# Stack copies of two batches in every second turn, and another order of the first batch

**Profile.** One profiled execution on the slowest core, in us unless ns is written; L12 is line 12 of the kernel. 1 busy time (PEld: TensorE's weight loads), 2 busy tenths in 40 slices (PEclk: granted clock), 3 DMA queues, 4 the chain that ended last, 5 costly groups with the idle time before them and its releaser, 6 DMA issues.

```text
span 807.5 us, 14560 instructions
## 1 busy us (share of the span) xinstructions
PE 764.6 (95%) x4972; PEld 261.4 (32%) x4972; DVE 699.1 (87%) x1338; ACT 596.7 (74%) x801; POOL 379.8 (47%) x525
## 2 busy tenths in 40 slices
PE   6889999999999999989999999999999999999994
PEld 3222232233333333333333333323333323333232
DVE  3788999989999999987999999998999999999405
ACT  2425888777887878776788888787787888877880
POOL 6343495354745764554554763243534252423430
PEclk9966999999999999998999999999999999999998
DMA  4234313442202113442201102353201010111101
GB/s 113 39 45 55 78 32 48 67 94 34 66 1 71 38 35 55 66 89 40 62 8 48 36 28 52 50 101 41 55 1 49 8 36 22 29 29 28 36 1 27
DMA packets 49209, 36.66 MB, mean 45 GB/s; under 512 B 20344, under 2 KB 42624, under 8 KB 49136
## 3 DMA queue, kind: packets, MB, share of 16 engines
q1 hardware_dynamic: 48218, 35.24, 22.1%
q10 hardware_dynamic: 918, 0.49, 0.3%
HBM read 14.64 MB, written 2.40 MB: 21 GB/s over the span
## 4 chain that ended last, share of the span: by engine, by line
PE 80%; DVE 8%; ACT 4%; issue 4%; DMA 3%; POOL 0%; ACTq 0%; SPq 0%; DVEq 0%; POOLq 0%
PE ps_o L1250 27%; PE ps_m L1108 19%; PE ps_s L1124 15%; PE ps_s L1212 8%; DVE mx L985 6%; ACT prob L843 3%; PE ps_s L1186 2%; DMA den<-o_sb 1%; PE ps_s L1195 1%; PE ps_s L1023 1%; PE ps_m L1258 1%; PE ps_s L1015 1%; PE ps_m L1086 1%; PE ps_m L1052 1%; DVE x L908 1%
## 5 line engine op out<-in xcount | busy, mean ns | idle before, releaser
L985 DVE TENSOR_REDUCE mx<-ps_m 128x1 f32<-128x512 f32 x1024 | 636.9, 682 | 48.8 <-PE ps_m L1108 48.1
L843 ACT ACTIVATE prob<-ps_s 128x1024 f32<-128x1024 f32 x512 | 496.5, 1021 | 24.5 <-PE ps_s L1124 16.9
L1250 PE MATMUL ps_o<-prob,v_ring 128*32 128x512 f32 x2048 | 274.0, 607 | 0.1
L1108 PE MATMUL ps_m<-k_st,q_st 48*128 48x512 bf16 x1024 | 229.3, 393 | 17.0 <-DVE mx L985 15.9
L1124 PE MATMUL ps_s<-q_st,k_st 51*128 51x512 bf16 x1024 | 200.1, 387 | 7.2 <-DMA q_st<-ms_t 3.2
L1108 PEld LDWEIGHTS ps_m<-k_st,q_st 48*128 48x128 bf16 x1024 | 70.2, 93 | 291.5 <-DVE mx L985 242.0
L674 POOL TENSOR_TENSOR zm<-z_t,oh_bc 128x1024 f32<-128x1024 f32 x28 | 80.8, 2917 | 18.2 <-PE ps_s L1124 13.7
L829 ACT ACTIVATE e_sb<-ps_s 128x128 f32<-128x128 f32 x112 | 31.1, 278 | 71.9 <-PE ps_s L1212 70.8
L682 POOL TENSOR_TENSOR x<-x,e_sb 128x256 f32<-128x256 f32 x42 | 30.5, 727 | 112.0 <-ACT e_sb L829 109.8
L1212 PE MATMUL ps_s<-ew_t,zm 128*128 128x128 f32 x448 | 80.2, 302 | 1.2 <-POOL zm L674 1.2
L1124 PEld LDWEIGHTS ps_s<-q_st,k_st 51*128 51x128 bf16 x1024 | 50.2, 93 | 84.2 <-ACT prob L843 16.4
(11 more groups left out here) (131 smaller groups left out, 481.6 us busy)
## 6 DMA issues: line engine op xcount, KB each, us to landing
oh_bc<-max_rows SPq DMA_DIRECT2D x14, 512.0 KB, 3.9
q_st<-split_sb SPq DMA_DIRECT2D x96, 64.0 KB
k_st<-split_sb SPq DMA_DIRECT2D x48, 128.0 KB
rc<-rc SPq DMA_DIRECT2D x48, 64.0 KB, 2.0
xres<-in_L_attn_x SPq DMA_DIRECT2D x32, 64.0 KB, 2.3
out<-x SPq DMA_DIRECT2D x31, 64.0 KB, 2.1
a_raw<-o_sb SPq DMA_DIRECT2D x60, 32.0 KB
a_rden<-rden_t SPq DMA_DIRECT2D x15, 128.0 KB
```

What stands on the lines that cost most here:

```text
L843: nc.scalar.activation(prob[:, s % SLOTS, :, :].rearrange("p a q -> p (a q)"), src[:, :], ACT.Exp, scale=SCALE).then_inc(s_sfree, 1)
L985: nc.vector.tensor_reduce(mx[:, hq % 2, j, a, tile, half_k:half_k + 1], src[:, :], AX.X, ALU.max).then_inc(s_mfree, 1)
L1108: mm(to[:, :], q_st[rows, par, half, 2 * hg + a, tile * P:(tile + 1) * P], k_st[rows, par, 2 * hg + a, half_k * HALF:(half_k + 1) * HALF], ...
L1250: ins = mm(ps_o[i * CG:(i + 1) * CG, :], v_ring[:, g % 2, tile, i, :], prob[:, (v + i // 2) % SLOTS, i % 2, :], start=tile == 0, stop=tile ...
```

**Timings so far.**

| what | value |
|---|---|
| time, median of 3 runs | 811.73 us (809.65 to 812.07) |
| the profiled execution's time | 809.29 us |
| its span | 807.5 us |
| TensorE matmuls busy | 764.6 us (95%) |
| VectorE busy | 699.1 us (87%) |
| ScalarE busy | 596.7 us (74%) |
| GpSimd busy | 379.8 us (47%) |
| mean granted TensorE clock | 0.973 |

**Reference program.**

```python
x = x + attn(layernorm(x))      # q, k, v = layernorm(x) @ qkv_w.T + qkv_b; q, k rotated
                                # softmax(q @ k.T * 8**-0.5) @ v, then proj_w, proj_b
z = layernorm(x)
x = x + z + one_hot(argmax(z @ gate_w.T)) picked from (z @ expert_w[e].T)
```

**Patch.**

- The copies of a batch's stack start at turn 33 of the batch before and not at turn 76, and for batches 2 and 3 one goes out in every second turn. Batch 1 keeps turn 76 and one in every turn.
- The copies of the first half of the queries go first, then the keys, then the second half of the queries. The first copy waits for the first split of the batch alone; the first key copy waits for all four.
- VectorE's statistics of the next batch are made one tile in a turn, and its load is issued 14 turns earlier.
- The bias column is loaded by ScalarE's queue, and in the first batch the bias matmuls go ahead of the weights, the sine table behind the transposes; ScalarE makes the high part of the queries ahead of the late keys.

```diff
-    turns = {"load": (-90,), "stats": (-72, -70, -68, -66), ... "stack": (76,)}
+    turns = {"load": (-104,), "stats": (-97, -95, -91, -89, -85, -81, -75, -73, -65), ... "stack": (33,)}
...
-        LOAD_ORDER = [(qk, half, j, r) for qk, half in ((1, 0), (0, 0), (0, 1)) for j in range(PAIR) for r in range(len(Q_PARTS))]
+        LOAD_ORDER = [(qk, half, j, r) for qk, half in ((0, 0), (1, 0), (0, 1)) for j in range(PAIR) for r in range(len(Q_PARTS))]
...
-                        now = [t - turn_of("stack", b)]
+                        every = 2 if b > 1 else 1
+                        now = [(t - turn_of("stack", b)) // every] if (t - turn_of("stack", b)) % every == 0 else []
...
+                        if b and at == EACH:
+                            sp.wait_ge(s_lo, 4 * b)
                         if b and at == 0:
-                            sp.wait_ge(s_lo, 4 * b)
+                            sp.wait_ge(s_lo, 4 * b - 3)
                             sp.wait_ge(s_sfree, S_AT["scores", (b - 1) * BATCH_TURNS - 1 if b > 1 else QUAD_TURNS - 1] + 1)
                         load_stack(sp, b, at)
...
+            def tile_statistics(b, n):
+                if n == 0:
+                    dve.wait_ge(s_x, 32 * b)
+                    dve.wait_ge(s_mv, b * TPB)
+                    dve.wait_ge(s_xn, 2 * b)
+                if n < TPB:
+                    nc.vector.bn_stats(bn6[:, n, :], x_sb[:, n, :]).then_inc(s_bn, 1)
+                if n > 0:
+                    dve.wait_ge(s_bn, b * TPB + n)
+                    nc.vector.bn_aggr(mv[:, n - 1, :], bn6[:, n - 1, :]).then_inc(s_mv, 1)
...
 def score_ring():
+    yield "biases",
     yield "weights",
-    for n in range(2):
-        yield "table", n, 0
+    yield "table", 0, 0
     yield "xt", 0, 0
     yield "xt", 0, 1
-    yield "biases",
+    yield "table", 1, 0
     yield "late qk", 1
...
             high_first(0, 1)
+            high_first(1, 0)
             late_k()
-            high_first(1, 0)
```

More of the change, by code:

```diff
@@ L74, in turn_of @@
 def turn_of(work, b, n=0):
-    turns = {"load": (-90,), "stats": (-72, -70, -68, -66), "root": (-63,), "xn": (-57, -45), "xt": (-51, -39, -5, -3),
-             "qk": (-37, -35, -19, -7, 13, 25, 27, 29), "turned": (-34, -6, 26, 30), "rope": (-31, 1, 33, 43), "split": (-13, 7, 39, 51), "v": (45, 57, 59, 61), "stack": (76,)}
-    early = {("load", 0): 0, ("stats", 0): 4, ("stats", 1): 5, ("stats", 2): 7, ("stats", 3): 8, ("root", 0): 17, ("xn", 0): 18, ("xn", 1): 21,
+    turns = {"load": (-104,), "stats": (-97, -95, -91, -89, -85, -81, -75, -73, -65), "root": (-63,), "xn": (-57, -45), "xt": (-51, -39, -5, -3),
+             "qk": (-37, -35, -19, -7, 13, 25, 27, 29), "turned": (-34, -6, 26, 30), "rope": (-31, 1, 33, 43), "split": (-13, 7, 39, 51), "v": (45, 57, 59, 61), "stack": (33,)}
+    early = {("load", 0): 0, **{("stats", n): (4, 4, 5, 5, 7, 7, 8, 8, 9)[n] for n in range(TPB + 1)}, ("root", 0): 17, ("xn", 0): 18, ("xn", 1): 21,
              ("xt", 0): 23, ("xt", 1): 25, ("xt", 2): 29, ("xt", 3): 31, ("qk", 0): 27, ("qk", 1): 33, ("qk", 2): 37, ("qk", 3): 39, ("qk", 4): 47, ("qk", 5): 49,
              ("qk", 6): 53, ("qk", 7): 55, ("turned", 0): 34, ("turned", 1): 40, ("turned", 2): 50, ("turned", 3): 56, ("rope", 0): 37, ("split", 0): 41, ("rope", 1): 45,
-             ("split", 1): 48, ("rope", 2): 53, ("split", 2): 56, ("rope", 3): 60, ("split", 3): 64, ("v", 0): 57, ("v", 1): 59, ("v", 2): 61, ("v", 3): 63}
+             ("split", 1): 48, ("rope", 2): 53, ("split", 2): 56, ("rope", 3): 60, ("split", 3): 64, ("v", 0): 57, ("v", 1): 59, ("v", 2): 61, ("v", 3): 63, ("stack", 0): 76}
     if b == 1 and (work, n) in early:
@@ L338, in load_x0 @@
                 eng.dma_start(x_sb[c * BLOCK:(c + 1) * BLOCK, f * UT:(f + 1) * UT, :], x[0].rearrange("(r t c) d -> c r t d", r=BLOCK, c=2)[c, :, f * UT:(f + 1) * UT, :]).then_inc(s_x0[f], 16)
-        LOAD_ORDER = [(qk, half, j, r) for qk, half in ((1, 0), (0, 0), (0, 1)) for j in range(PAIR) for r in range(len(Q_PARTS))]
+        LOAD_ORDER = [(qk, half, j, r) for qk, half in ((0, 0), (1, 0), (0, 1)) for j in range(PAIR) for r in range(len(Q_PARTS))]
         EACH = PAIR * len(Q_PARTS)
         EARLY = EACH + EACH // 2
-        FIRST_ORDER = LOAD_ORDER[EACH:2 * EACH] + LOAD_ORDER[:EACH] + LOAD_ORDER[2 * EACH:]
         def load_stack(eng, b, n):
-            qk, half, j, r = LOAD_ORDER[n] if b else FIRST_ORDER[n]
+            qk, half, j, r = LOAD_ORDER[n]
             heads, rows = slice(j * ROW_TILE, (j + 1) * ROW_TILE), slice(j * ROW_TILE + r * HD, j * ROW_TILE + (r + 1) * HD)
@@ L369, in _ @@
             load_x0(sp, 1)
-            sp.dma_start(b_cols[:, :], qkv_b[0:2 * D].rearrange("(c p) -> p c", p=P), allow_slow_non_contiguous=True).then_inc(s_bqk, 16)
             sp.wait_ge(s_wqkv, 16)
-            sp.wait_ge(s_bqk, 16)
             sp.wait_ge(s_x0[0], 32)
@@ L688, in _ @@
             act.dma_start(ident_rot[:, :, :], ident_rot_c).then_inc(s_ident, 16)
+            act.dma_start(b_cols[:, :], qkv_b[0:2 * D].rearrange("(c p) -> p c", p=P), allow_slow_non_contiguous=True).then_inc(s_bqk, 16)
             for n, const in enumerate((cos_c, sin_c)):
@@ L709, in v_copy, with table_half @@
                 nc.scalar.activation(v_nat[:, b % 2, 2 * n:2 * n + 2, :].rearrange("p t d -> p (t d)"), src[:, 0:2 * P], ACT.Copy).then_inc(s_sfree, 1)
+            src = filled_with("biases",)
+            nc.scalar.activation(b_qk[:, :, :].rearrange("p a b -> p (a b)"), src[:, 0:4], ACT.Copy).then_inc(s_sfree, 1)
             src = filled_with("weights")
             nc.scalar.activation(w_t[:, :, :].rearrange("p c d -> p (c d)"), src[:, 0:5 * P], ACT.Copy).then_inc(s_sfree, 1)
[L714 to L720, removed]
+            def table_half(n, half):
+                table = (cos_t, sin_t)[n]
+                src = filled_with("table", n, half)
+                nc.scalar.activation(table[:, half * HALF:(half + 1) * HALF].rearrange("p (c r) -> p c r", r=BLOCK), src[:, 0:HALF].rearrange("p (r c) -> p c r", r=BLOCK),
+                                     ACT.Copy, scale=sign[:, 0:1] if n else 1.0).then_inc(s_sfree, 1)
+            table_half(0, 0)
             xt_copy(0, 0, UT)
             xt_copy(0, 1, UT)
-            src = filled_with("biases",)
-            nc.scalar.activation(b_qk[:, :, :].rearrange("p a b -> p (a b)"), src[:, 0:4], ACT.Copy).then_inc(s_sfree, 1)
+            table_half(1, 0)
             def high_first(n, qk):
@@ L746, in _ @@
             high_first(0, 1)
+            high_first(1, 0)
             late_k()
-            high_first(1, 0)
             middle_first(0, 1)
             middle_first(1, 0)
-            table_half(1)
+            for n in range(2):
+                table_half(n, 1)
             first_q(0)
@@ L874, in _ @@
                 ins.then_inc(s_xn, 1)
-            dve.wait_ge(s_sfree, S_AT["biases",] + 1)
             for n, qk in enumerate((1, 0)):
                 for a, table in ((0, cos_t), (1, sin_t)):
+                    if n == 0:
+                        dve.wait_ge(s_sfree, S_AT["table", a, 0] + 1)
                     src = filled_with("qk", qk, a)
@@ L915, in _ @@
                 for b in range(1, B):
-                    for n in range(4):
+                    for n in range(TPB + 1):
                         if t == turn_of("stats", b, n):
-                            statistics(b, 2 * n, 2 * n + 2)
+                            tile_statistics(b, n)
                 g = LAST if t == L_INVERT else quad_due(t, Q_INVERT)
@@ L1024, in values @@
                 ins.then_inc(s_sfull, 1)
-            pe.wait_ge(s_wqkv, 16)
             pe.wait_ge(s_idp, 1)
-            to = fill_s("weights")
-            for qk in range(2):
-                mm(to[:, qk * 2 * P:(qk + 1) * 2 * P], w_nat[:, qk, :], id_perm[:, :, :].rearrange("p a f -> p (a f)"), start=True, stop=True)
-            mm(to[:, 4 * P:5 * P], w_nat[:, 2, :], ident, start=True, stop=True).then_inc(s_sfull, 1)
[L1033 to L1042, removed]
             to = fill_s("biases",)
@@ L1047, in _, with table_half @@
             ins.then_inc(s_sfull, 1)
-            pe.wait_ge(s_sfree, S_AT["weights",] + 1)
-            pe.wait_ge(s_sfree, S_AT["xt", 0, 0] + 1)
+            pe.wait_ge(s_wqkv, 16)
+            to = fill_s("weights")
+            for qk in range(2):
+                mm(to[:, qk * 2 * P:(qk + 1) * 2 * P], w_nat[:, qk, :], id_perm[:, :, :].rearrange("p a f -> p (a f)"), start=True, stop=True)
+            mm(to[:, 4 * P:5 * P], w_nat[:, 2, :], ident, start=True, stop=True).then_inc(s_sfull, 1)
+            def table_half(n, half):
+                to = fill_s("table", n, half)
+                mm(to[:, 0:HALF], sel, tables[:, n, :].rearrange("p (r c) -> p r c", c=GROUPS_C)[:, :, half * GROUPS_C // 2:(half + 1) * GROUPS_C // 2], start=True, stop=True).then_inc(s_sfull, 1)
+            pe.wait_ge(s_sel, 1)
+            pe.wait_ge(s_tables, 32)
+            table_half(0, 0)
```

(4 more changed lines are left out.)

**Forecast.** The prediction took TensorE and VectorE together, both nearly always busy, to bound the loop. It summed 811.73 - 2.2 (wait) - 3.0 (low clock) - 0.7 (first batch) = 805.8 us, range 802.5 to 810.0.

**Outcome.** The edit cost 2.3% of the run time.

The change makes the kernel slower: 828.86 us (median of four runs, 828.48 to 829.62) against 811.28 us, a ratio of 1.023 with a 95% interval of 1.0204 to 1.0256. The profiled execution took 829.62 us, its span is 827.8 us.

The account below looks back on a forecast made before the run.

Parts of the forecast that it names:

- a wait of TensorE of 2.2 us for the row maxima, and the low clock behind it: Batch 2, scores beginning at 363.72 us: idle of 2.16 us and 3.0 us of lost clock would vanish, about 5.2 us.
- a third of its time free: SyncE's queue in batch 2's copy stretch: full before, about a third free after, so row maxima are issued on time.
- one in two turns: Stack copies, each about 0.64 us of SyncE's queue, spread over twice as many turns; no size of its own.
- The way in which the forecast could end on the other side: Other row maxima come late, two 5.2 us stalls in place of one, 816.9 us; slower was given 0.07.
- the longer stretch: First possible cause of the slower case: copies over more turns make other row maxima late, giving 816.9 us.
- the keys' wait for the split: SyncE's queue, first key copy: expected to cost nothing; also second possible cause of the slower case, 816.9 us.
- The price of one stall, 5.2 us: Batch 2's late row maxima: 2.16 us of TensorE idle plus 3.0 us of work lost to the low clock.
- The new order of the first batch: Bias matmuls, 1.02 us, move from between transposes and projections to ahead of the weights; gain 0.7 us.
- The statistics by tile: VectorE's statistics do the same work in smaller pieces; size 0.

**Why the prediction was wrong.**

The prediction said that in batch 2 a wait of TensorE of 2.2 us for the row maxima, and the low clock behind it, would vanish, some 5.2 us. That was right in kind: the wait there is 0.59 us, the clock stays at 1.00, and the changed kernel regains 4.2 us at that place.

It said that, with the copies over twice as many turns, SyncE's queue would have a third of its time free and the row maxima would be issued on time. This is the step that failed. It counted a copy as the 0.64 us that its issue takes, and looked at one place. Behind the store of the reciprocal sums the transfers moved some 70 GB/s, so that a key copy (one copy into the stack of keys, 128 KB) takes by estimate about 1.9 us, three times its issue. The change also turned the order round, keys behind the first half of the queries, and the prediction gave that no price, in batch 1 least of all, where the copies keep their turns and their pace. With keys first again in that batch alone, and the wait that belongs to that order, its stall was gone.

The main cause of the 17.6 us (828.9 against 811.3) is that order. In all three batches it puts key copies into SyncE's queue ahead of the 16 KB store of the reciprocal sums. In batch 1 that store's read could be issued only 8.8 us after the store, against 3.0 us before; the queue is in order, so the row maxima behind it came late, and TensorE stood idle for 10.7, 6.1 and 5.3 us in the three batches, with the clock at 0.50 behind each stall. With the order alone put into the kernel before, it took 842.5 us against 811.2. With the keys of batch 1 first again, the changed kernel took 819.6 us. With the keys of batches 2 and 3 set between two stores as well, it took 804.0 us against 811.2 for the kernel before (ratio 0.993, 0.989 to 0.997), with the same early start and slow pace.

The Trainium skill says under "Why a DMA increments its semaphore by 16 and not by 1" in DMA: Bandwidth & Descriptors that a transfer runs on the largest number of engines, up to 16, that divides the slowest dimension of both its sides. By that rule a key copy, 64 partitions into 8, runs on 8 of the 16 engines, by estimate a share of 0.5. The trace agrees nearly, with a DMA share of 0.54 to 0.57 while keys were moving.

The prediction took "one in two turns" for a pace. SyncE does not follow the turns; it issues everything up to its next wait. In the changed kernel eight query copies went out back to back within 5.6 us at 279.7 us, and a turn number decides only between which waits a copy stands. The kernel before showed it too: eight key copies left from 312.11 to 317.38 us, and then nothing until 332.43.

The way in which the forecast could end on the other side was named as two such stalls in place of one, by the longer stretch or by the keys' wait for the split, at 816.9 us. The kind of event was right, the cause was not. The longer stretch is kept in the version that took 804.0 us, and in the changed kernel no copy of batches 1 to 3 shows a wait of SyncE for a split; that this wait costs nothing was forecast rightly. The price of one stall, 5.2 us, was too low: the three cost 12.9, 8.1 and 7.4 us, 28.4 in all. A late store delays the row maxima twice, at the issue and again at the landing behind more keys: in batch 1 the scores began 6.95 us after the row maxima were issued, against 3.2 us in the stall of the kernel before.

The new order of the first batch was given 0.7 us. The first matmul for the maxima did start 1.1 us earlier (29.22 against 30.30 us), but by turn 8 half of that was gone, and at turn 64 the changed kernel was 0.4 us behind. In two of the later versions with the same first batch, turn 8 began 1.7 us later than before; and with the order alone changed, the first batch being as in the kernel before, turn 64 began 1.2 us later too. Of this term no gain is shown. The statistics by tile were put at 0, and nothing in the traces speaks against it, but no run took them alone.

**What to carry to other kernels.**

Price a transfer by its bytes and the rate that the profile shows, not by its issue, and look at what small, urgent transfer stands behind it in the same queue, above all one whose landing that queue itself waits for. When a queue is programmed by turns but runs ahead to its next wait, the turn decides only the order. Set the large copies into a stretch between two such waits; here the place of the keys among the copies, at the same start and pace, was worth 24.9 us (828.9 to 804.0).

**What the runs showed of the hardware.**

A store of 16 KB was followed by its read after 3.0 us behind queries of 64 KB and after 8.8 us behind keys of 128 KB. Moving the key copies from SyncE's queue to ScalarE's brought the changed kernel from 828.9 to 813.4 us, against 810.4 for the kernel before, but not all of the harm went: in one batch the store still needed 8.05 us, though no key stood ahead of it in its own queue. The Trainium skill, in DMA: Bandwidth & Descriptors under "Issuing engines are not separate DMA queues", says that transfers of all issuing engines run on the same 16 engines and interleave. The 8.05 us agree with that. The same section of the Trainium skill says that a second issuing engine saves only the time of issue. In the two other batches the read followed the store after 4.3 and 4.6 us, against 7.4 and 7.1 with the keys in SyncE's queue; but ScalarE also issued the keys in smaller groups, so this run does not settle whether the second queue or the spacing made the store faster.

In the kernel before, TensorE stood idle for 2.16 us and the granted clock was then 0.50, the lower of its two levels, from 366 to 370 us. Behind the waits of 10.7, 6.1 and 5.3 us in the changed kernel it was at 0.50 as well, from 188 to 192, 332 to 336 and 520 to 524 us.
